# Pad rows of the expert regions written during attention, in place of after the counts

**Trace summary.** The page is one execution under the profiler, slowest core; times in us unless marked ns, Lnnn a source line. Parts: engine busy times, 40 slices in busy tenths (PEclk is TensorE's granted clock), DMA queues, the critical chain, the costliest instruction groups (busy, mean ns, idle before and its releaser), DMA issues. The chain is left out here.

```text
span 1596.9 us, 36673 instructions
## 1 busy us (share of the span) xinstructions
PE 1421.5 (89%) x10509; PEld 1235.3 (77%) x10509; DVE 1102.3 (69%) x4106; ACT 1033.0 (65%) x3829; POOL 901.6 (56%) x1233
## 2 busy tenths in 40 slices
PE   6799999999999999999999999999995688889940
PEld 4688888888878888888888888888884688889940
DVE  4466677776677777777767777677656577777765
ACT  3577777777777777776777767777762455555535
POOL 4355665666666666566665566656544255545555
PEclk8899999999999999999999999999998899999975
DMA  3000000000000000000000000000001776667746
GB/s 88 11 11 10 16 15 15 17 18 14 17 15 16 18 15 16 15 16 18 15 16 15 17 15 18 16 15 8 10 10 42 222 221 211 216 200 231 206 140 203
DMA packets 64625, 96.19 MB, mean 60 GB/s; under 512 B 10892, under 2 KB 48786, under 8 KB 64306
## 3 DMA queue, kind: packets, MB, share of 16 engines
q1 hardware_dynamic: 44738, 71.90, 15.1%
q0 software_dynamic: 8896, 16.94, 3.1%
q10 hardware_dynamic: 10800, 5.06, 1.2%
HBM read 71.55 MB, written 23.35 MB: 59 GB/s over the span
## 5 line engine op out<-in xcount | busy, mean ns | idle before, releaser
L696 ACT ACTIVATE probs<-ps_s,neg_max 128x128 f32<-128x128 f32 x1024 | 361.7, 366 | 291.2 <-DVE neg_max L929 291.2
L511 POOL TENSOR_TENSOR probs_n<-probs,inv_sum 128x512 f32<-128x512 f32 x256 | 265.9, 1039 | 250.4 <-DVE inv_sum L935 248.4
L1348 PE MATMUL ps_s<-kvT,u_sb 128*128 128x128 f32 x2048 | 281.1, 280 | 0.8 <-issue 0.8
L1348 PEld LDWEIGHTS ps_s<-kvT,u_sb 128*128 128x128 f32 x2048 | 255.2, 192 | 34.2 <-issue 33.1
L1381 PE MATMUL ps_t<-pT,kv_rows 128*128 128x512 f32 x512 | 262.2, 594 | 0.8 <-DVE pT L941 0.8
L1361 PE MATMUL ps_o<-value_w,tT 128*128 128x128 f32 x2048 | 260.7, 275 | 2.6 <-ACT tT L707 2.4
L1361 PEld LDWEIGHTS ps_o<-value_w,tT 128*128 128x128 f32 x2048 | 244.0, 192 | 4.5 <-ACT tT L707 4.5
L929 DVE TENSOR_REDUCE neg_max<-ps_s 128x4 f32<-128x512 f32 x256 | 176.2, 688 | 101.8 <-PE ps_s L1348 101.4
L609 POOL DMA_INDIRECT y_rows<-wvT,f_id x144 | 145.6, 1011 | 160.8 <-DVE wvT L1265 111.2
L696 ACT ACTIVATION_READ_ACCUMULATOR probs<-ps_s,neg_max 128x1 f32 x1024 | 208.1, 203 | 0.0
L523 POOL DMA_INDIRECT x_rows<-routed,pos_i x128 | 136.8, 1069 | 120.4 <-DVE pos_i L1037 99.5
(11 more groups left out here) (268 smaller groups left out, 3164.2 us busy)
## 6 DMA issues: line engine op xcount, KB each, us to landing
u_sb<-in_expert_w SPq DMA_DIRECT2D x45, 578.0 KB
tT<-in_expert_w SPq DMA_DIRECT2D x27, 578.0 KB
f_x<-x_rows SPq DMA_DIRECT2D x72, 130.0 KB
tT<-y_rows SPq DMA_DIRECT2D x16, 512.0 KB, 4.5
x_raw<-in_x SPq DMA_DIRECT2D x64, 64.0 KB, 1.8
c_raw<-in_ctx_in SPq DMA_DIRECT2D x64, 64.0 KB, 2.0
out<-u_sb ACTq DMA_DIRECT2D x16, 256.0 KB, 2.7
y_rows<-wvT,f_id POOLq DMA_INDIRECT x144
```

What stands on the lines that cost most here:

```text
L511: nc.gpsimd.tensor_tensor(probs_n[:, sl], probs[:, sl], inv_sum[:, sl, :].rearrange("p (u o) -> p u o", o=1).to_broadcast([P, UP, P]), ALU ...
L696: last = nc.scalar.activation(probs[:, sl, j], ps_s[sl][:, j * P:(j + 1) * P], ACT.Exp, bias=neg_max[:, sl, j:j + 1], accum_out=sums[:, sl ...
L1348: last = nc.tensor.matmul(ps_s[sl][:, j * P:(j + 1) * P], u_sb[:, c // 2, BT * p + b, h:h + 2].rearrange("p h s -> p (h s)"), kvT[:, c, 2 ...
```

**Timings so far.**

| | before |
|---|---|
| time, median of 3 | 1594.77 us (1588.36 to 1599.34) |
| profiled execution, its time | 1598.73 us |
| profiled execution, its span | 1596.9 us |
| PE busy | 1421.5 us (89%) |
| VectorE busy | 1102.3 us (69%) |
| ScalarE busy | 1033.0 us (65%) |
| GpSimd busy | 901.6 us (56%) |
| DMA moved | 96.19 MB, mean 60 GB/s |
| HBM written | 23.35 MB |

**Computes.**

```python
x = _layernorm(x + _L0_attn_ref(x, ...), axis=-1)              # linear attention over 64 tokens
x = _layernorm(x + _L0_xattn_ref(ctx_1024, x, ...), axis=-1)   # 16 heads of 64, softmax over 128 keys
x = _layernorm(x + _L0_ffn_ref(x, ...), axis=-1)

# _L0_ffn_ref: each token goes to the 2 best of 8 experts
logits = jnp.einsum('bsd,de->bse', x, Wg) + bg
probs = jax.nn.softmax(logits, axis=-1)
topk_vals, topk_idx = jax.lax.top_k(probs, TOP_K)
...
h = jnp.einsum('bsd,edf->besf', x, W1) + b1[None, :, None, :]
h = jax.nn.gelu(h, approximate=False)
y = jnp.einsum('besf,efd->besd', h, W2) + b2[None, :, None, :]
out = jnp.einsum('bse,besd->bsd', probs, y)
```

**Change tried.** Before the pipeline's periods start only the dump is padded, as before. In each of the first 66 periods the SyncE queue now also writes pad rows over 128 rows of each of the 8 regions (`clear(n)`, 1024 rows). The scatter of tile j waits for `clear(j)`: before tile j is placed no expert can have more than 128 j rows, and after it no more than 128 (j + 1). Four semaphores count the clears, and a clear waits for the one four before it. The pads after the counts, `pad_f`, `pad_i` and their waits are gone. Two further parts: SyncE issues the weights of the first expert tile, then the first row load, and only then the weights of tiles 1 and 2; and ScalarE runs one Gelu on a junk element once the last gate exponential is done, which loads the Gelu table there.

```diff
-            sp.dma_start(x_rows[E * CAP:E * CAP + T, :].rearrange("(b p) d -> p b d", p=P), pad_rows).then_inc(pad_filled, 16)
+            sp.dma_start(x_rows[E * CAP:E * CAP + T, :].rearrange("(b p) d -> p b d", p=P), pad_rows).then_inc(dump_filled, 16)
             load(4)
             load(5)
+
+            regions = x_rows[0:E * CAP, :].rearrange("(e r) d -> r e d", e=E)
+
+            def clear(n):
+                q = n % PAD_RING
+                sp.wait_ge(pad_filled[q], 16 * (n // PAD_RING))
+                sp.dma_start(regions[n * P:(n + 1) * P], pad_row[:].rearrange("p (o d) -> p o d", o=1).to_broadcast([P, E, ROW])
+                             ).then_inc(pad_filled[q], 16)
 
             def period(t, c):
                 if on(t, 6):
                     load(t + 6)
+                if t < CAP // P:
+                    clear(t)
 
             periods(sp, period)
 
-
-            sp.wait_ge(tab_ready, 1)
-            for e in range(E // 2):
-                at = sp.value_load(pad_i[0:1, e:e + 1], min_val=0, max_val=E * CAP - T)
-                sp.dma_start(x_rows[bass.ds(at, T), :].rearrange("(b p) d -> p b d", p=P), pad_rows).then_inc(pad_filled, 16)
...
                 sp.dma_start(f_x[:, q % RING], x_rows[bass.ds(base, T), :].rearrange("(p b) d -> p b d", p=P)).then_inc(f_in[q % RING], 16)
+                if isinstance(i, int) and i == 0:
+                    for n in range(1, AHEAD):
+                        weights(n, n)
                 if not isinstance(i, int) or i + AHEAD < NF:
                     weights(i + AHEAD, (q + AHEAD) % W_RING)
 
 
-            sp.wait_ge(tab_ready, 2)
-            for i in range(AHEAD):
-                weights(i, i)
+            sp.wait_ge(tab_ready, 1)
+            weights(0, 0)
             for s in x_routed:
                 sp.wait_ge(s, 16 * NT)
-            sp.wait_ge(pad_filled, 16 * (E + 1))
+            for q, s in enumerate(pad_filled):
+                sp.wait_ge(s, 16 * len(range(q, CAP // P, PAD_RING)))
+            sp.wait_ge(dump_filled, 16)
             rolled_turns(sp, NF, ffn, W_RING, W_RING)
...
                 pool.wait_ge(pos_done, j + 1)
+                pool.wait_ge(pad_filled[j % PAD_RING], 16 * (j // PAD_RING + 1))
                 settle(pool)
                 pool.indirect_dma_start(
...
             periods(act, period)
 
-            act.wait_ge(tab_ready, 1)
-            act.wait_ge(pad_ready, 5)
-            for e in range(E // 2, E):
-                at = act.value_load(pad_i[0:1, e:e + 1], min_val=0, max_val=E * CAP - T)
-                act.dma_start(x_rows[bass.ds(at, T), :].rearrange("(b p) d -> p b d", p=P),
-                              pad_row[:].rearrange("p (o d) -> p o d", o=1).to_broadcast([P, TB, ROW])).then_inc(pad_filled, 16)
+            act.wait_ge(gexp_done, NT)
+            nc.scalar.activation(sq_junk[:, 0, 0:1], eps_ln[:, 0:1], ACT.Gelu)
...
             then(nc.vector.tensor_scalar(cnt_up[:], B_RANK[0:1], float(T - 1), None, ALU.add))
-            nc.vector.tensor_tensor(pad_f[:], B_RANK[0:1], rbase[0:1], ALU.add).then_inc(tab_base, 1)
             then(nc.vector.tensor_copy(cnt_i[:], cnt_up[:]))
-            dve.wait_ge(tab_base, 1)
-            nc.vector.tensor_copy(pad_i[:], pad_f[:]).then_inc(tab_ready, 1)
```

More of the change, by code:

```diff
@@ L186, in decoder_layer @@
         cum_nt = sb("cum_nt", [1, E])
-        pad_f = sb("pad_f", [1, E])
-        pad_i = sb("pad_i", [1, E], I32)
         past = sb("past", [1, NF, E])
@@ L298, in decoder_layer @@
         weight_done atf_done picked_done mask_done seen_done rows_kept rids_kept rank_ps pos_all_done pos_sel_done pos_f_done
-        pos_done pad_ready cnt_ps tab tab_base tab_ready f_xT_ps f_x_upper_done f_xT_done f_w_upper_done f_w1_hi_done f_w1_lo_done f_h_ps f_h_done f_y_ps f_yb_done f_id_done f_y_done
+        pos_done pad_ready cnt_ps tab tab_ready f_xT_ps f_x_upper_done f_xT_done f_w_upper_done f_w1_hi_done f_w1_lo_done f_h_ps f_h_done f_y_ps f_yb_done f_id_done f_y_done
         e_sum_done e_z_done e_stats e_moments e_eps e_rstd e_nm_done e_out_done""".split()
@@ L307, in decoder_layer @@
          top_done, top_at_done, den_i_done, weight_done, atf_done, picked_done, mask_done, seen_done, rows_kept,
-         rids_kept, rank_ps, pos_all_done, pos_sel_done, pos_f_done, pos_done, pad_ready, cnt_ps, tab, tab_base,
+         rids_kept, rank_ps, pos_all_done, pos_sel_done, pos_f_done, pos_done, pad_ready, cnt_ps, tab,
          tab_ready, f_xT_ps, f_x_upper_done, f_xT_done, f_w_upper_done, f_w1_hi_done, f_w1_lo_done, f_h_ps, f_h_done, f_y_ps, f_yb_done, f_id_done, f_y_done, e_sum_done, e_z_done, e_stats,
@@ L312, in decoder_layer @@
         x_routed = [sem("x_routed0"), sem("x_routed1")]
-        pad_filled = sem("pad_filled")
+        PAD_RING = 4
+        pad_filled = [sem(f"pad_filled{q}") for q in range(PAD_RING)]
+        dump_filled = sem("dump_filled")
         f_in = [sem(f"f_in{q}") for q in range(RING)]
```

**Estimate beforehand.** The prediction took a serial chain of DMA waits to bound the passage from attention to experts. From 1594.8 us it took 6.5 us gained and added 1 us for clears: 1589 us, range 1580 to 1600.

**Outcome.** The edit hardly moved the run time (-0.33%).

| | before | after |
|---|---|---|
| time, median of 20 | 1592.74 us (1586.21 to 1599.34) | 1586.93 us (1581.42 to 1592.88) |
| ratio | | 0.9967, 95% interval 0.9953 to 0.9981 |
| profiled execution, its time | 1598.73 us | 1584.37 us |
| profiled execution, its span | 1596.9 us | 1582.4 us |
| PE busy | 1421.5 us (89%) | 1422.1 us (90%) |

The account below looks back on a forecast made before the run.

Parts of the forecast that it names:

- The change takes the pads out of this chain: Passage from attention to experts: without pads in the serial DMA waits, the first row load goes out some 6 us earlier.
- The gate behind both: First row load at the passage: it then waits only for the last scatter, landed at 1237.7 us instead of 1243.93.
- The expert stage should keep the gain: Expert stage behind the passage: with TensorE 90% busy there, the earlier start carries through, -6.5 us.
- I charge 1 us: Attention stage: 66 added clears, 35 MB in all, cost 1 us, as inputs load tiles ahead and scatters have slack.
- The strongest case against: Attention stage: clear bursts delay short transfers, TensorE waits 0.4 us in 64 periods, costing 26 us; slower by over 1%: 0.09.
- the VectorE steps: Passage before the experts: two steps taken from the tables, with the Gelu table load moved ahead, may bring half a us.

**Why the prediction was right or wrong.**

The forecast was 1589 us, 5.5 us under the time of before, from 6.5 us gained and 1 us paid. Measured were 1586.93 us and a ratio of 0.9967 (0.9953 to 0.9981), 5.3 us. The sum came out; its account of the gain did not, and that the two agree to 0.2 us is in part luck.

**The main cause.** Two delays were removed together, where the forecast saw one. The first row load of the expert stage stood before two gates at once: the pads had to land, and SyncE first had to issue three weight loads, 1.3 us apiece. Only the removal of both lets it go: 8.3 us after the counts of tokens per expert reach VectorE instead of 13.3, and the first expert matmul after 12.8 us instead of 18.4. With the pads moved alone the row load went out after 10.9 us and the kernel took 1.0001 of the time before; with the order of loads and the early Gelu alone it went out after 12.0 us and the kernel took 1.0009; both together, the full change, measured 0.9967, and 0.9981 on a second chip. That the early start is what makes the full change faster is concluded from these medians: the traces show the start, not how its gain reaches the end. With both delays gone but without the early Gelu the row load also went out after 8.4 us, and the kernel took 0.9992 (0.9974 to 1.0011), which is clear neither of the full change nor of no gain.

**The step that failed: "The change takes the pads out of this chain", and with them some 6 us.** It booked the whole delay of the first row load on the pads. The kernel before waited only 2.4 us for them (3.9 us with the new order of loads and the early Gelu, but the pads kept); until that wait began, the same queue was busy issuing the three weight loads, which the prediction listed and gave no price. The change happened to move them as well.

**The gate behind both, missed by 1.8 us.** The prediction let the row load go out near 1237.7 us, when the last scatter lands. It went out at 1239.51: the tables are ready at 1236.94, the first weights go out at 1238.04, and the rows after them. That made the load 4.4 us earlier, not 6 (4.9 us counted from the counts).

**"The expert stage should keep the gain": not as said.** The first expert matmul was 5.1 us earlier in the trace, the second tile's transposes 2.2 us, the first finished tile 0.1 us. Two things delay the first tiles. The second row load, issued behind the weights of tiles 1 to 3, brings its rows late; put ahead of the weights of tiles 2 and 3, the second transposes came 2.5 us sooner after the counts and the copy of the first finished tile's ids 3.0 us, part of which may be an earlier full clock. And TensorE, which waits in between, was granted 0.50 of its clock from 1244 to 1255 us and the full one from 1256, where before it had the full clock from 1253 us on; how much of the 5.1 us each of the two takes is not separated. The Trainium skill, page "DMA: Bandwidth & Descriptors", section "Queues, rings and completion order", says that each DMA engine takes the descriptors of a ring in ring order; the trace agrees, with 5.2 us from the issue of the second row load to its transposes behind three weight loads, against 2.6 us for the first one, behind one weight load.

**"I charge 1 us" for the clears: not contradicted.** With the clears added and the pads kept, the kernel took 1.0006 (0.9991 to 1.0022) of the time before, and TensorE was busy 1115.45 of 1160 us against 1116.55. The interval allows anything from a gain of 1.4 us to a cost of 3.5. The strongest case against, 0.4 us lost in each of 64 periods, did not occur.

**The early Gelu, for which half a us was booked with the VectorE steps,** shows no effect of its own: 0.9997 (0.9984 to 1.0011) when it was the only change. What it is worth together with the rest stays open, as said above. The two VectorE steps are worth 0.3 us at most: without them the tables were ready 0.2 to 0.3 us sooner after the counts, but so they were in one trace of a kernel that kept them. The Trainium skill, page "ScalarE: Activation LUTs", section "What ACT_TABLE_LOAD costs", gives about 1283 ns for the load and 1380 ns for a drain with it. The load measures 1.28 us here; of the drain the traces show nothing on the path: in the kernel before, the first Gelu starts at 1252.08 us, right behind a load that began at 1250.79. The load begins 1.7 us after the first expert matmul, and with the table already loaded the first Gelu itself starts 1.7 us after it.

**What stays open.** After the first tile, the two traces of the full change are 0.6 and 0.0 us ahead of the one of before, counted from the counts, while the medians differ by 3.0 to 7.5 us on one chip and 0.8 to 5.3 on the other. The clock's return moves the first tile's end too: with the early Gelu alone it came 28.9 us after the counts against 27.0, with the full clock back from about 1259 us instead of 1253. The 72 tiles took anything from 257.6 to 279.1 us, and behind them all nine traces took 59.7 to 61.8, so what sets one execution apart from another is the pace of the tiles. The mean for the 72 tiles is 265.5 us over the five traces with the pads moved and 273.6 over the four with the pads kept; but the two traces of the full change alone lie 13.7 us apart, and the kernel with the fastest trace measured 1.0001. So it isn't shown how much of the median gain is the earlier start, and whether the change also shifts the odds of a faster pace. The traces show a start ahead at the first and second tile in every kernel with both gates removed, and of the kernels without both, none measured clearly faster than before. Two of the three kernels with both removed did, the one without the early Gelu did not.

**What to carry to other kernels.**

Before pricing the removal of a wait, list everything that the waiting instruction still has behind or beside it, the issuing of its own queue's earlier loads included: with two gates the gain of removing one is the difference to the other (2.4 us here, not 6), and two edits that each measure as nothing can measure as something together. Follow an early start through the next two tiles before booking it, since the loads that follow share its queue. And where executions of one program spread by 10 us, a pair of profiles tells where an instruction stands in the passage, never what the change is worth; for that take the medians.

**What the hardware showed that was not expected.**

The expert stage, one instruction stream with the same data, runs at different rates. Two executions of the changed program needed 263.8 and 277.5 us for the same 72 tiles; over nine executions of eight programs it was 257.6 to 279.1 us. A pair of tiles takes about 7.95 us in one rhythm and 7.2 (or 6.9) in the other, and a trace can hold stretches of both. What selects it was not tried.

When TensorE gets its full clock back after the pause at the start of the expert stage also differs between executions. The first trace of the full change, and then the second trace of the same program (busy us and count of TensorE, its weight loads, VectorE, ScalarE and GpSimd, then the granted clock, the DMA share and GB/s):

```profile
1248.00:1252.00 4.00, 1.21 (x4) 0.84 (x5) 1.64 (x5) 0.00 (x0) 0.00 (x0) 0.50 1.01 383
1252.00:1256.00 4.00, 4.00 (x21) 4.00 (x20) 1.49 (x4) 2.08 (x5) 0.00 (x0) 0.51 0.55 191
1256.00:1258.00 2.00, 2.00 (x20) 2.00 (x20) 0.76 (x4) 0.00 (x1) 0.00 (x0) 1.00 0.01 4
```

```profile
1248.00:1252.00 4.00, 0.94 (x4) 0.73 (x5) 1.61 (x5) 0.40 (x2) 0.00 (x0) 0.86 1.00 366
1252.00:1256.00 4.00, 4.00 (x21) 4.00 (x20) 1.51 (x4) 2.09 (x5) 0.00 (x0) 0.50 0.51 176
1256.00:1258.00 2.00, 2.00 (x13) 2.00 (x13) 0.00 (x0) 0.00 (x0) 0.00 (x0) 0.58 0.01 4
```

In the second one the full clock came (0.86 on average) just when TensorE stood waiting for the second rows, busy 0.94 of 4 us; it was back at half when work resumed, and stayed low beyond 1256 us. At the two levels, 1.2 and 2.4 GHz, matmuls of 256 columns follow each other every 0.21 and 0.12 us. The Trainium skill, page "TensorE: Matmul & The Clock Gate", section "Part 1: The HAM clock gate (the "warmup" mystery)", says that these are the only two levels and that the number of slow matmuls differs from run to run of one kernel. Both traces of this program agree.
